# Two graph layers over 50,000 nodes: the order at the end of pass 3, whole masks and adds, a fifth result slot

## The chip, the cores and the metric

One Trainium2 chip, one of its cores. The metric is the device time of one execution in microseconds; the profile is a separate execution of the same program, recorded by the hardware profiler.

## What is computed

The reference, cut to what matters (N = 50,000 nodes, E = 25,000 edges sorted by `dst`, D = 96 features, 32 edge features, all float32):

```python
h = relu(layernorm(x))
# L0: two SAGE convolutions
h = relu(mean_aggr(h) @ Wl1.T + bl1 + h @ Wr1.T)
h = mean_aggr(h) @ Wl2.T + bl2 + h @ Wr2.T
x = x + h
# L1: gated messages
h = relu(layernorm(x))
e = concat([h[src], edge_attr])
m = gelu(e @ mW1 + mb1) @ mW2 + mb2
g = sigmoid(gelu(e @ gW1 + gb1) @ gW2 + gb2)
agg = segment_sum(m * g, dst)
u = gelu(concat([h, agg]) @ uW1 + ub1) @ uW2 + ub2
x = x + layernorm(h + u) * ln_g + ln_b
```

`mean_aggr(h)` is the segment sum of `h[src]` over `dst`, divided by the degree.

## The kernel before

A first block loads indices and weights (lines 246 to 315), a second one would sort the edges if they were not sorted (it only reads a flag here), and then come four passes, each a block of its own that starts behind a barrier of all engines: `first_pass` (first convolution), `second_pass` (second one), `third_pass` (messages, and the node part of the update) and `fourth_pass` (the rest of the update, second layer norm, output). Within a pass each engine has its own list of instructions, written out by hand in ticks, and semaphores alone tie the lists together. `ticks(count, (lag, part), ...)` (line 82) runs tick t by calling each part, in the order written, with t - lag; `at_lags` does the same for one function of several lags. An engine works through its list strictly in order, so an instruction that waits holds all behind it.

Nodes come in 49 tiles of 1,024 rows (128 partitions x T = 8 rows), edges in 49 units of 512 (Q = 4 groups of 128). Each pass handles in one tick one tile of nodes and one unit of edges, at different lags.

**First block.** SyncE issues six loads of indices, `dst` and biases, then waits for `s_const` and issues ten weight loads. ScalarE waits for `s_const` and issues eleven weight loads (line 263) and the copy of the edge attributes (line 264). GpSimd waits for the indices, gathers 128 rows of `x` into `same[:, 0, 0:D]` (line 278, semaphore `s_primed`), and then writes constants; the memset of `ones` raises `s_const`. Pass 1's VectorE waits for `s_primed` before `number_rows`.

**Passes 1 and 2.** GpSimd issues for each unit four indirect gathers of source rows (line 482) and four indirect scatters of results (line 487), 392 in a pass. In pass 1 VectorE writes for each unit the masks `same` (line 696) and `follows` (`mask_follows`, line 705: is this edge's `dst` that of the last edge of the group before), the latter with four instructions of 128 columns. In pass 2 VectorE adds the two halves of the rows, `add` (line 960, four instructions per tile in two calls of two) and `add_edges` (line 967, two per unit). `carry` (line 475) carries sums from group to group.

**Pass 3.** Per tick t, on VectorE (`step`): `gates` and `gate_messages` of unit t-4, `add_edges` and statistics of unit t, `add_rows` and statistics of tile t-4, `carry` of unit t-5, `copy_sums` of unit t-6 (line 1314, from PSUM bank OUT; then `result`), the inverse square roots, `shift_by`, and last `bias_rows` of tile t-5 (line 1250: adds `ln_b` to the kept `x1`, behind `rows_normed`). ScalarE's order: `normalize` (t-1), `copy_rows` first half (t-6), `gelus` (t-2), `normalize_rows` (t-5, line 1388) around `copy_cols`, `tanh` (t-3), `copy_rows` second half, `copy_row_cols` (line 1400). TensorE's order is in the listing below: `multiply_rows(n, 0)` (line 1528), `hide`, `message`, `turn`, `weigh` (line 1498), `aggregate`, `multiply_rows(n, 1)`, `turn_rows` (line 1512). `multiply_rows` and `weigh` share the bank OUT and take turns: each waits until the other's product has been copied out.

For the last six units, `u + 6 >= UNITS`, the order differs: `weigh` stands first in the tick, and `multiply_rows` (`ahead`) asks for one result more before its first half:

```python
ahead = n + 2 + ROWS_BEHIND >= UNITS
weighed = min(n + ROWS_BEHIND - 4 + (1 if ahead else h), UNITS)
```

The last KEPT = 10 tiles (n >= FIRST_KEPT = 39) are not written to memory: `x1`, `h2` and `before` of them stay in the SBUF region `same`, in place of masks that are no longer needed, and pass 4 reads them there. Tiles before 39 are stored by SyncE (`keep`), which waits for `rows_biased`. SyncE's `load` of a kept tile waits for `rows_turned` of the tile three before.

**Pass 4.** Tiles come in an order in which the 10 kept ones are spread among the 39 loaded ones. Per tile: VectorE adds (line 1664), TensorE transposes (1787) and multiplies (1803, 1806), VectorE takes statistics (1672), GpSimd the inverse root (1650), ScalarE normalizes into a result slot (1768, behind the store that last used the slot), VectorE multiplies by `ln_g` (1711) and adds `x1` (1719), SyncE stores (1637). There are four result slots, three in `work` and one, `free[0]`, in `same` behind the kept tiles; slot j % 4.

## Time and profile before

| | us |
|---|---|
| three timed runs, median (lowest, highest) | 1856.57 (1854.83, 1857.2) |
| the profiled execution's own time | 1851.35 |
| its span in the trace | 1849.7 |

| engine | busy us | share | instructions |
|---|---|---|---|
| TensorE, matmul | 1433.2 | 77% | 8976 |
| TensorE, weight load | 1159.2 | 63% | 8976 |
| VectorE | 1163.0 | 63% | 5423 |
| ScalarE | 1001.3 | 54% | 2550 |
| GpSimd | 1294.5 | 70% | 1240 |

The shares are means over four passes with different limits, so they say little by themselves. Pass 1 runs from about 14 to 531 us of the span, pass 2 from 533 to 1052, pass 3 from 1055 to 1595, pass 4 from 1597 to the end. In the rows below PE is TensorE, PEld its weight loads, DVE VectorE, ACT ScalarE, POOL GpSimd, SP SyncE; a q behind a name is the sequencer, which issues DMAs. A GpSimd indirect DMA counts as busy while it is being issued, not while its data moves.

### The profile page before, as it was taken

To read this page: it belongs to the slowest core of one execution; us is meant where nothing else is said; L and a number is where in the kernel's file an instruction comes from. 1 tells how busy PE (TensorE), PEld (TensorE's weight loads), DVE (VectorE), ACT (ScalarE), POOL (GpSimd) and SP (SyncE) were. 2 spreads that over 40 slices of the span, in tenths; PEclk is the share of its full clock that TensorE was granted. 3 is DMA by queue.
4 is the path that set the end of the run, shared out by engine and by line. 5 is a ranking of instruction groups with operands and counts; after the bars stand their busy time and mean duration, and the time that the engine had idled before them with its cause. 6 is when DMAs were issued, how large, how long until landed. Compare 5 with 4: busy or idle time off the path is not lost. (4 is left out here: it accounts for less than half of the span.)

```text
span 1849.7 us, 30895 instructions
## 1 busy us (share of the span) xinstructions
PE 1433.2 (77%) x8976; PEld 1159.2 (63%) x8976; DVE 1163.0 (63%) x5423; ACT 1001.3 (54%) x2550; POOL 1294.5 (70%) x1240
## 2 busy tenths in 40 slices
PE   3676888877748878786776479988998896788985
PEld 1565677755627767565565257777776775677774
DVE  2555777755504333233323289999998895499998
ACT  1555787755502222222222068878887783477776
POOL 5776777777777777777777777777777773344443
PEclk8677998897878878989889699999999997799998
DMA  8999999954349999986665257888788852489996
GB/s 230 257 259 268 280 276 253 254 145 128 86 155 288 287 293 308 321 262 209 191 211 161 63 168 259 272 264 266 263 271 256 253 168 66 176 333 360 364 373 239
DMA packets 377535, 441.09 MB, mean 238 GB/s; under 512 B 258876, under 2 KB 284732, under 8 KB 377304
## 3 DMA queue, kind: packets, MB, share of 16 engines
q1 hardware_dynamic: 326660, 343.08, 60.9%
q0 software_dynamic: 43936, 77.19, 14.5%
q10 hardware_dynamic: 6772, 18.83, 2.9%
q8 instruction: 75, 1.23, 0.3%
q14 instruction: 92, 0.75, 0.1%
HBM read 248.87 MB, written 193.42 MB: 239 GB/s over the span
## 5 line engine op out<-in xcount | busy, mean ns | idle before, releaser
L487 POOL DMA_INDIRECT third<-work,row_i x196 | 196.3, 1001 | 91.6 <-issue 57.6
L482 POOL DMA_INDIRECT work<-first,src_i x196 | 199.7, 1019 | 62.5 <-issue 57.6
L487 POOL DMA_INDIRECT second<-work,half_i x196 | 199.4, 1017 | 59.7 <-issue 58.2
L487 POOL DMA_INDIRECT first<-work,half_i x196 | 195.1, 995 | 65.0 <-issue 58.2
L482 POOL DMA_INDIRECT work<-second,src_i x196 | 192.3, 981 | 62.3 <-issue 58.2
L456 PE MATMUL psum<-ones,ident 128*128 128x512 f32 x350 | 173.3, 644 | 57.0 <-DVE work L1217 25.6
L774 ACT ACTIVATE work<-work,shift,rstd 128x96 f32<-128x96 f32 (+1 forms) x392 | 150.2, 456 | 113.0 <-DVE shift L743 113.0
L1650 POOL TENSOR_TENSOR rstd<-var_eps,minus_half 128x8 f32<-128x8 f32 x49 | 112.0, 2285 | 133.7 <-DVE var_eps L1694 133.7
L475 DVE SCALAR_TENSOR_TENSOR aggs<-follows,aggs,psum 97x128 f32<-97x128 uint8 x585 | 197.4, 337 | 1.7 <-PE psum L845 0.9
L1023 ACT ACTIVATE work<-psum 128x384 f32<-128x384 f32 (+1 forms) x98 | 45.4, 489 | 232.4 <-DMA second<-work 163.2
L482 POOL DMA_INDIRECT same<-in_x,src_i x128 | 128.1, 1001 | 45.9 <-issue 38.1
L1528 PE MATMUL psum<-uw1n,work 97*128 97x96 f32 (+1 forms) x784 | 114.6, 292 | 58.2 <-issue 28.3
L456 PEld LDWEIGHTS psum<-ones,ident 128*128 128x128 f32 x350 | 69.7, 209 | 131.2 <-issue 97.4
L1528 PEld LDWEIGHTS psum<-uw1n,work 97*128 97x128 f32 (+1 forms) x784 | 100.1, 200 | 77.8 <-issue 56.6
L967 DVE TENSOR_TENSOR work<-work 128x192 f32<-128x192 f32 x98 | 30.7, 354 | 185.7 <-DMA work<-first,src_i 185.7
L1054 PEld LDWEIGHTS psum<-wr,work 96*128 96x128 f32 (+1 forms) x784 | 122.4, 223 | 35.2 <-issue 16.9
L821 PE MATMUL psum<-ident,work 128*96 128x128 f32 (+1 forms) x392 | 62.5, 295 | 85.5 <-ACT work L774 85.5
L1051 PE MATMUL psum<-work,ident 128*128 128x384 f32 (+1 forms) x196 | 100.4, 600 | 30.7 <-ACT work L1023 30.7
L1768 ACT ACTIVATE work<-psum,shift,rstd 128x96 f32<-128x96 f32 (+1 forms) x296 | 99.4, 443 | 42.4 <-DMA out<-work 24.3
L1806 PEld LDWEIGHTS psum<-uw,work 97*128 97x128 f32 (+1 forms) x784 | 104.0, 193 | 26.9 <-issue 2.0
L1388 ACT ACTIVATE work<-work,shift,rstd 128x96 f32<-128x96 f32 x312 | 119.8, 462 | 0.0
L1054 PE MATMUL psum<-wr,work 96*128 96x96 f32 (+1 forms) x784 | 117.7, 301 | 0.0
(146 smaller groups left out, 3808.0 us busy)
## 6 DMA issues: line engine op xcount, KB each, us to landing
work<-in_x SPq DMA_DIRECT2D x96, 384.0 KB
work<-first SPq DMA_DIRECT2D x48, 768.0 KB
work<-second SPq DMA_DIRECT2D x39, 768.0 KB
first<-fill SPq DMA_DIRECT2D x25, 750.0 KB
second<-fill SPq DMA_DIRECT2D x25, 750.0 KB
third<-zeros SPq DMA_DIRECT2D x25, 750.0 KB
first<-work SPq DMA_DIRECT2D x48, 384.0 KB
second<-work SPq DMA_DIRECT2D x48, 384.0 KB
```

What stands on the lines that cost most here:

```text
L456: nc.tensor.matmul(by_tile(bank(7, 512)), ident[:, :], ones[:, :].rearrange("p (a i) -> p a i", a=1).broadcast_to([P, Q, P]), start=True, ...
L475: nc.vector.scalar_tensor_tensor(out=aggs[0:W, s, k * P:(k + 1) * P], in0=follows[0:W, u * Q + k, :], scalar=before, in1=bank(4 + s, 512)[ ...
L482: pool.indirect_dma_start(to[:, k, :], None, table, at).then_inc(done, 16)
L487: pool.indirect_dma_start(table, at, of[:, k, :], None).then_inc(done, 16)
L774: last = nc.scalar.activation(normed[0:p, s, k * D:(k + 1) * D], x_rows[0:p, s4, k * D:(k + 1) * D], ACT.Relu, bias=shift[0:p, s, k:k + 1] ...
L1051: nc.tensor.matmul(bank(2 + h, H * D)[0:p, :], ident[0:p, 0:p], x_rows[0:p, s, h * H * D:(h + 1) * H * D], start=True, stop=False)
L1054: last = nc.tensor.matmul(bank(2 + h, 512)[0:p, k * D:(k + 1) * D], cols[0:D, v % 4, k * P:k * P + p], wr2[:, :], start=False, stop=k == H ...
L1388: last = nc.scalar.activation(rows_in(n)[0:p, (T + k) * D:(T + k + 1) * D], rows_in(n)[0:p, k * D:(k + 1) * D], ACT.Relu, bias=shift[0:p, ...
L1528: last = nc.tensor.matmul(bank(OUT, 512)[0:p, k * D:(k + 1) * D], row_cols[0:W, h, k * P:k * P + p], uw1n[:, :], start=True, stop=True)
L1650: pool.tensor_tensor(rstd2[:, s, :], var_eps2[:, s, :], minus_half[:, :], ALU.pow)\
L1768: last = nc.scalar.activation(results[j % 4][0:p, t * D:(t + 1) * D], bank(OUT + (2 * j + h) % OUTS, H * D)[0:p, k * D:(k + 1) * D], ACT.I ...
L1806: last = nc.tensor.matmul(to[0:p, k * D:(k + 1) * D], cols[0:W, v % 4, k * P:k * P + p], uw2[:, :], start=False, stop=k == H - 1)
```

## The change

- The priming gather, `s_primed` and the waits on it are removed.
- `mask_follows` writes its four masks with one instruction of 4 x 128 columns; pass 2's `add` makes one instruction of its two (4 rows x 96), `add_edges` one of its two.
- Pass 3: TensorE keeps one order and one set of waits in all ticks (`ahead` is gone). `bias_rows` of kept tiles comes one tick later, at lag 6 instead of 5; tick 44 has none, tick 54 has one.
- Pass 4: five result slots instead of four, the fifth being `free[1]`; `% 4` becomes `% 5` for results and stores.

```diff
-                pool.wait_ge(s_edges, 48)
-                pool.indirect_dma_start(same[:, 0, 0:D], None, x, bass.IndirectOffsetOnAxis(ap=src_i[:, 0:1], axis=0))\
-                    .then_inc(s_primed, 16)
...
                     def mask_follows(u):
-                        for k in range(Q):
-                            here = line[:, u % 3, 1 + k * P:1 + (k + 1) * P]
-                            before = line[:, u % 3, k * P:k * P + 1]
-                            last = nc.vector.tensor_tensor(follows[:, u * Q + k, :], here,
-                                                           before.broadcast_to([P, P]), ALU.is_equal)
-                        last.then_inc(masked, 1)
+                        here = by_tile(line[:, u % 3, 1:1 + Q * P])
+                        before = by_tile(line[:, u % 3, 0:Q * P])[:, :, 0:1]
+                        nc.vector.tensor_tensor(follows[:, u * Q:(u + 1) * Q, :], here,
+                                                before.broadcast_to([P, Q, P]), ALU.is_equal).then_inc(masked, 1)
...
                     def add(n, h):
-                        for t in range(h * H, (h + 1) * H, 2):
-                            v = in_rows[0:p, s, :].rearrange("p (t d) -> p t d", t=T)[:, t:t + 2, :]
-                            last = nc.vector.tensor_tensor(v[:, :, 0:D], v[:, :, 0:D], v[:, :, D:2 * D], ALU.add)
-                        last.then_inc(added, 1)
+                        v = in_rows[0:p, s, :].rearrange("p (t d) -> p t d", t=T)[:, h * H:(h + 1) * H, :]
+                        nc.vector.tensor_tensor(v[:, :, 0:D], v[:, :, 0:D], v[:, :, D:2 * D],
+                                                ALU.add).then_inc(added, 1)
...
+                    def biased_at(t):
+
+                        soon, late = number(t, ROWS_BEHIND + 1), number(t, ROWS_BEHIND + 2)
+                        if soon is not None and soon < FIRST_KEPT:
+                            return soon
+                        return late if late is not None and late >= FIRST_KEPT else None
+
                     for t in range(UNITS + 6):
-                        step(t, number(t, 0), number(t, ROWS_BEHIND), number(t, ROWS_BEHIND + 1), number(t, 4), number(t, 5),
+                        step(t, number(t, 0), number(t, ROWS_BEHIND), biased_at(t), number(t, 4), number(t, 5),
                              number(t, 6))
...
-                        ahead = u + 6 >= UNITS
                         if u + 4 >= ROWS_BEHIND:
-                            pe.wait_ge(rows_copied, min(2 * (u + 4 - ROWS_BEHIND) + (0 if ahead else 1), 2 * STEPS))
+                            pe.wait_ge(rows_copied, min(2 * (u + 4 - ROWS_BEHIND) + 1, 2 * STEPS))
...
-                        ahead = n + 2 + ROWS_BEHIND >= UNITS
-                        weighed = min(n + ROWS_BEHIND - 4 + (1 if ahead else h), UNITS)
+                        weighed = min(n + ROWS_BEHIND - 4 + h, UNITS)
...
-                    ticks(UNITS, (6, lambda u: weigh(u) if u + 6 >= UNITS else None),
-                          (2 + behind, lambda n: multiply_rows(n, 0)), (2, hide), (3, message), (1, turn),
-                          (6, lambda u: weigh(u) if u + 6 < UNITS else None), (4, aggregate),
-                          (2 + behind, lambda n: multiply_rows(n, 1)), (1 + behind, turn_rows))
+                    ticks(UNITS, (2 + behind, lambda n: multiply_rows(n, 0)), (2, hide), (3, message), (1, turn),
+                          (6, weigh), (4, aggregate), (2 + behind, lambda n: multiply_rows(n, 1)),
+                          (1 + behind, turn_rows))
...
-            results = [result_rows[:, 0, :], result_rows[:, 1, :], result_rows[:, 2, :], free[0]]
+            results = [result_rows[:, 0, :], result_rows[:, 1, :], result_rows[:, 2, :], free[0], free[1]]
...
-                        if j >= 4:
-                            act.wait_ge(stored[j % 4], landed(order, j - 4, 4))
+                        if j >= 5:
+                            act.wait_ge(stored[j % 5], landed(order, j - 5, 5))
```

## Rows read from the trace of the kernel before

**Rows 1.** GpSimd's issues in 15:165, 165:505, 505:531, 534:1040: busy, mean ns, idle.

```profile
L487 POOL DMA_INDIRECT first<-work,half_i x3 | 3.3, 1085 | 6.2 <-DMA first<-fill 5.5 <-issue 0.6
...
L487 POOL DMA_INDIRECT first<-work,half_i x173 | 172.5, 997 | 52.7 <-issue 52.7
...
L487 POOL DMA_INDIRECT first<-work,half_i x21 | 20.3, 968 | 6.4 <-issue 5.2 <-DMA first<-work,half_i 0.9 <-DVE work L689 0.3
...
L482 POOL DMA_INDIRECT work<-first,src_i x196 | 199.7, 1019 | 62.5 <-issue 57.6 <-POOLq L114 3.0 <-ACT msgs L1005 1.8
```

**Rows 2.** Busy time by stretch, the five engines; then clock, DMA share, GB/s.

```profile
1512.00:1597.00 85.00, 59.50 (x357) 50.83 (x356) 48.43 (x230) 39.73 (x101) 39.91 (x41) 0.78 0.20 62
1597.00:1850.00 253.00, 205.36 (x1372) 171.34 (x1372) 230.77 (x834) 178.31 (x490) 111.95 (x49) 0.94 0.90 335
```

**Rows 3.** Timeline of the start: start us, length us, engine, line, instruction.

```profile
0.91 0.40 SPq L248 DMA_DIRECT2D src_i<-in_src  x1
...
3.64 0.42 SPq L253 DMA_DIRECT2D fill<-in_bl  x1
...
4.30 1.17 POOL L278 DMA_INDIRECT same<-in_x,src_i  x1 [3.69 <-DMA next_i<-in_dst]
...
6.12 0.40 ACTq L263 DMA_DIRECT2D wr<-in_Wr1t  x1
...
9.35 0.42 SPq L256 DMA_DIRECT2D lnb<-in_ln_b  x1
...
11.08 0.59 ACTq L264 DMA_DIRECT2D attr_sorted<-in_edge_attr  x1
...
15.05 1.01 POOL L482 DMA_INDIRECT same<-in_x,src_i  x1 [7.16 <-POOLq L340]
```

**Rows 4.** Timeline in passes 1 and 2: two GpSimd issues beside VectorE's runs.

```profile
71.00 1.83 POOL L482 DMA_INDIRECT same<-in_x,src_i  x1 [0.30 <-issue]
71.12 0.89 DVE L705 TENSOR_TENSOR follows<-work 128x128 uint8<-128x128 int32 x4
...
704.30 1.61 POOL L487 DMA_INDIRECT second<-work,half_i  x1 [0.30 <-issue]
704.43 0.62 DVE L960 TENSOR_TENSOR work<-work 128x192 f32<-128x192 f32 x2
```

**Rows 5.** Groups of VectorE in pass 2: count, busy us, mean ns, idle.

```profile
L960 DVE TENSOR_TENSOR work<-work 128x192 f32<-128x192 f32 x192 | 59.4, 351 | 43.5 <-DMA work<-first 43.5
...
L975 DVE TENSOR_TENSOR work<-psum,inv_deg 128x384 f32<-128x384 f32 x49 | 27.3, 557 | 132.4 <-DMA second<-work,half_i 67.4 <-PE psum L1075 64.8
```

**Rows 6.** Timeline of one tick of pass 3's body.

```profile
1512.04 0.55 DVE L1314 COPY work<-psum 128x384 f32<-128x384 f32 x1
...
1514.92 1.13 PE L1528 MATMUL psum<-uw1n,work 97*128 97x96 f32 x8 [0.25 <-ACT work L1400]
...
1519.78 1.03 PE L1498 MATMUL psum<-uw1e,aggs 96*128 96x96 f32 x8
...
1521.65 0.55 DVE L1314 COPY work<-psum 128x384 f32<-128x384 f32 x1
```

**Rows 7.** Timeline of pass 3's end.

```profile
1530.34 0.55 DVE L1314 COPY work<-psum 128x384 f32<-128x384 f32 x1
...
1531.04 1.99 PE L1528 MATMUL psum<-uw1n,work 97*128 97x96 f32 x8 [5.86 <-DVE work L1314]
...
1540.48 1.16 DVE L1250 TENSOR_TENSOR same<-same,lnb 128x192 f32<-128x192 f32 x4 [7.18 <-ACT same L1388]
...
1546.16 0.55 DVE L1314 COPY work<-psum 128x384 f32<-128x384 f32 x1
...
1581.25 0.55 DVE L1314 COPY work<-psum 128x384 f32<-128x384 f32 x1
...
1589.24 0.56 DVE L1314 COPY work<-psum 128x384 f32<-128x384 f32 x1 [1.52 <-PE psum L1498]
```

**Rows 8.** Timeline of pass 4, VectorE behind TensorE.

```profile
1714.71 0.76 DVE L1672 BATCH_NORM_STATS2 bn<-psum 128x6 f32<-128x96 f32 x4 [0.78 <-PE psum L1806]
```

More of the change, by code:

```diff
@@ L221, in gnn_kernel @@
         s_flag = sem("s_flag")
-        s_primed = sem("s_primed")
         flag_f = sb("flag_f", [P, 1])
@@ L662, in number_rows @@
                         done(nc.vector.tensor_scalar(half_i[:, :], b[:, :], 2.0, 1.0, ALU.mult, ALU.add))
-                    dve.wait_ge(s_primed, 16)
                     number_rows()
@@ L1592, in fourth_pass @@
             agg_in = [sem(f"u_agg{s}") for s in range(4)]
-            stored = [sem(f"u_stored{s}") for s in range(4)]
+            stored = [sem(f"u_stored{s}") for s in range(5)]
             ones_set = sem("u_ones")
@@ L1633, in store @@
                     def store(j):
-                        n, s = order[j], j % 4
+                        n, s = order[j], j % 5
                         sp.wait_ge(result, j + 1)
@@ L1639, in _ @@
                     ticks(STEPS, (0, load), (8, store))
-                    for s in range(4):
-                        sp.wait_ge(stored[s], landed(order, max(range(s, STEPS, 4)), 4))
+                    for s in range(5):
+                        sp.wait_ge(stored[s], landed(order, max(range(s, STEPS, 5)), 5))
                 @block.gpsimd
```

14 lines of the change are left out of this document (6 added, 8 removed).

## The prediction

> **What bounds the kernel now.** I read the page first, then the busy time by stretch, then GpSimd's groups and the timeline, pass by pass, because the four passes have different limits.
>
> The profiled execution took 1851.35 us, of which the trace spans 1849.7; the three timed runs have a median of 1856.57, 5.2 above it. I sum against 1851.35 and add the 5.2 back at the end.
>
> Passes 1 and 2 are bound by GpSimd's issue of indirect DMAs. In each there are 392 of them, one takes about 1 us, and in front of each are 0.3 us named "issue" (57.6 us for 196): the engine waited for nobody. Only 5.5 us of pass 1 are a real wait, for the fills of `first` ahead of the first scatter; pass 2 has hardly any after its first gather [rows 1]. So in these passes a microsecond less on GpSimd is a microsecond less of span, and VectorE, TensorE and ScalarE are off the path.
>
> In the body of pass 3 VectorE is full and one tick lasts as long as its instructions. At its end something else rules: from 1512 to 1597 us VectorE is busy 48.4 of 85 us, TensorE 59.5, GpSimd 39.9, and the granted clock is 0.78 [rows 2]. No engine is full: the engines wait for one another in a ring. Pass 4 is VectorE's: 230.8 of 253 us [rows 2].
>
> **The start: the priming gather goes.** GpSimd's gather needs `src_i`, starts at 4.30, ends at 5.47, and only then come the memsets behind which `s_const` stands. The weight loads of ScalarE's queue therefore start at 6.12 and its last issue (the copy of the edge attributes) ends at 11.67; SyncE's last weight load ends at 9.77. Pass 1's first gather goes out at 15.05, 3.4 us behind that 11.67 [rows 3]. Without the gather GpSimd can begin its memsets when SyncE begins, at 0.91; two short memsets and that of `ones` took 5.47 to 6.12, 0.65 us, so `s_const` comes at about 1.6. ScalarE's issues, 5.55 us long, end at 7.1. SyncE's first six loads end at 4.06, and its ten weight loads (6.12 to 9.77, 3.65 us) follow directly: 7.7. SyncE's queue is late next. 11.67 - 7.7 = 3.9 us gained, and GpSimd, which pass 1 hangs on, starts that much sooner. Bounds: the first indirect DMA of the execution took 1.17 us against 1.01 for pass 1's first, so moving "first" costs 0.2 in these rows; if the DMAs of the weights issue slower side by side, 2 are left; the top is 4.5. Pass 1's fill wait does not eat it, since fills and loads start sooner too. The two removed waits on `s_primed` had long been over. I take 3.9.
>
> **Whole masks and adds (147 + 98 + 49 instructions fewer).** Their VectorE time is worth nothing itself: it lies beside GpSimd's issues. But they touch the issues. At 71.00 us a gather took 1.83 us instead of 0.97; VectorE ran the four masks of `follows` back to back from 71.12 for 0.89 us. At 704.30 a scatter took 1.61; two adds ran from 704.43 for 0.62 [rows 4]. In both the issue ends 0.82 to 0.86 us after the run of VectorE: it reaches a point some 0.13 us in, is held until the run is over, and then does the rest. With VectorE idle, at pass 1's end, an issue takes 968 ns; in pass 2 the mean is 1019, in pass 1's middle 997 [rows 1]. So pass 2 loses (1019 - 968) x 392 = 20 us to holding; pass 1 behind its fill wait (997 - 968) x 173 = 5 us on its scatters, and I put 3 on the 88 gathers among them, 8 us together (what is lost before the fill wait is given back at it).
>
> Merged, an add over 384 elements takes about 0.56, as VectorE's 384-element product does, against 0.35 for each of the old ones and 0.62 for the overlapped pair [rows 5]; a mask over 512 about 0.70 by scaling that, against 0.89. A hold is hit in proportion to its length and lasts half of it, so the loss goes with the square: pass 2 keeps (0.56/0.62)^2 = 0.81 of 20 us, a gain of 3.9; in pass 1 I give the masks half of the 8 us (VectorE has other two-input work there), of which 1 - (0.70/0.89)^2 = 38% goes, 1.5 us. Bounds for both: a gain of 9, were the masks' and adds' loss to fall by twice as much, and a loss of 8, the case below where runs don't hold.
>
> The Trainium skill speaks against this edit, in "SBUF — State Buffer", section "Who interferes with whom": a VectorE instruction with two SBUF inputs contends with a GpSimd instruction that reads SBUF, and whoever is first has the port for the whole instruction. Taken as written, the port would come free after each short add, and one long instruction would hold it longer. The four masks above held the issue to the end of their gapless run, so here the merged form is the shorter hold; by the rule the sum would lose 8 us instead of gaining 5.4.
>
> **Pass 3's end.** Follow `copy_sums` (L1314), one per tick. In the body it runs at 1512.04 and 1521.65, a tick of 9.6 us; TensorE's `multiply_rows(n,0)` follows at 1514.92, with no wait on that same tick's result; hide, message and turn follow, and `weigh` at 1519.78, ending 1520.81 [rows 6]. So TensorE's ring is 8.8 us. From tick 49 on (`ahead`) it is another: `multiply_rows(n,0)` stands behind the same tick's `copy_sums`. At 1530.34 comes `copy_sums`, at 1531.04 the matmul, after 5.86 us idle; hide, ScalarE's gelus and its `normalize_rows` queue behind it in order, and VectorE's `bias_rows` waits 7.18 us for these, up to 1540.48; only then can VectorE reach the next `copy_sums` at 1546.16 [rows 7]. That is everything in series: 15.8 us for one tick. The six last copies stand at 1530.34 to 1589.24: 58.9 us for five ticks.
>
> The change cuts this ring twice: the old order asks only for the tick before, and for kept tiles `bias_rows` moves one tick back, where its ScalarE input is long done (nothing in pass 3 reads it; pass 4 does, behind a barrier). Tick 44 has no bias at all, worth up to 1.16 us since VectorE is full there; TensorE's ring of 8.8 under a 9.6 us tick lets about 0.8 through. The walk: copy 43 at 1529.5. VectorE's own tick without the wait is 15.82 - 7.18 = 8.64, TensorE's at most 8.8 and shrinking as hide and message run out. Copies 44, 45, 46 at about 1538.2, 1546.9, 1555.5. In the last two ticks VectorE has little to do, and TensorE's chain multiply, turn, copy, multiply, copy, weigh sets the pace; the old tail's last one took 1581.25 to 1589.24, 8.0 us at a partly low clock [rows 7]. So copies 47 and 48 at 1563.5 and 1571.5. Gain 17.8 us; what follows (four scatters, landing, barrier) moves along, and the one added bias behind copy 48 (1.16 us) lies beside the four scatters, 5 us. Bounds: both last ticks at full clock take 5.6 each, gain 22.5; all of the tail at the lower level, below.
>
> SyncE's loads of kept tiles wait for `rows_turned` of three tiles before; that comes sooner too, two ticks ahead of their use.
>
> **Pass 4's fifth slot.** ScalarE often waits there for a store to land, but VectorE, busy 230.8 / 49 = 4.71 us a tile, hides nearly all, and only twice does the stall reach it by over half a microsecond, 0.78 us at 1714.71 and the same pattern once before [rows 8]. These two make 1.5 us; I add 0.4 for shorter ones, 1.9 us; late next is VectorE itself, full. Bounds 0 (DMA share is 0.90, so a store may just land later) and 2.2.
>
> **Sum.** 3.9 + 1.5 + 3.9 + 17.8 + 1.9 = 29.0; 1851.35 - 29.0 = 1822.4, and against the timed median 1856.6 - 29.0 = 1827.6.
>
> **Rivals.**
> A. The port comes free after every instruction: holds go from two of 0.35 to one of 0.56, (0.56^2)/(2 x 0.35^2) = 1.27, +5 us in pass 2 and some +3 in pass 1. Total gain 29.0 - 5.4 - 8 = 15.6: 1841. Against it: the issue at 71.00 outlasted four masks, not one [rows 4]. 8%.
> B. The clock falls in pass 3's tail. A row-multiply took 1.99 us there against 1.13 in the body [rows 6, 7]. Stretched by that 1.76, TensorE's ring of 8.8 is 15.5 us in the first tick; I put 13 for the next (no turn) and 9.5 for the other three: copy 48 near 1586.5, the tail gains 2.7 instead of 17.8, all of it 13.9: 1842.7. For it: the 0.78 of [rows 2]. Against: the old tail idles TensorE for 5 to 6 us at a stretch, the new one for 2 or 3. 10%.
> C. Slower: the merged adds fall in step with GpSimd. They start when GpSimd's own gathers land, so they could meet an issue every time, at full length: 147 x 0.56 + 49 x 0.70 = 117 us against 28 now: with the other 23.6 still gained, 1856.6 - 23.6 + 89 = 1922 at worst. It decides once the holds reach 28 + 23.6 = 52 us, about 90 of the 196 merged instructions. Against it: today, in the same arrangement, the mean loss of 51 ns per issue is far from that. 4%.
> D. The tail change does nothing because `weigh`, now behind hide and message, is late by what the ring had cost; then 11.2 us remain, 1845.4, or with A as well about 3, near no change. The body, in this same order, ticks at 9.6, which speaks against it. 6%, of which 2% within 0.2%.
> Forecast: 72%.
>
> A difference under 0.2% (3.7 us) can't be told from no change. Range: 1815 (22.5 in the tail, 4.5 at the start, 9 from the holds) to 1845, which takes in A and B. Faster 0.94, same 0.02, slower 0.04.
>
> **What would show it.** Pass 1's first gather at 11 instead of 15.05. GpSimd's mean issue in pass 2 near 1009 ns, and no issue over 1.55 us; above 1019 means A or C. In pass 3's tail `copy_sums` about every 8.7 us, `bias_rows` with no wait in front, `multiply_rows` with none of 5 us; 16 us steps mean D, TensorE pieces of 2 us mean B. Pass 4: no VectorE wait behind a store. The prediction is wrong if the last `copy_sums` stands less than 10 us nearer to the start of its pass.

## The result and the profile after

The changed kernel takes 1826.68 us in the median of four runs (1824.6 to 1829.1); the kernel before took 1855.7 beside it (1849.11 to 1857.2). The ratio is 0.9851, with an interval of 0.9824 to 0.9878: 29.0 us faster. I had predicted 1827.6, a gain of 29.0, with a range of 1815 to 1845. The total came out as predicted, but not every term of it: the start and the masks together gave about half, and the first gather came at 17.45 where I had put it at 11. The interval allows a gain of 22.6 to 32.7 us, so the agreement to a tenth is luck.

The profiled execution took 1825.85 us (span 1824.2), 25.5 under the one before. Its ledger, read from the ends of GpSimd's indirect DMAs in the timeline:

| stretch | before | after | gained | predicted |
|---|---|---|---|---|
| pass 1, end of the last issue | 531.04 | 528.24 | 2.8 | 5.4 |
| pass 2, first gather to last scatter | 518.3 | 512.3 | 6.1 | 3.9 |
| pass 3, first gather to last scatter | 539.6 | 523.3 | 16.3 | 17.8 |
| last scatter to the end | 254.8 | 254.5 | 0.3 | 1.9 |

Busy time by stretch, after. The columns are those of [rows 2]; both stretches are about as long as theirs, the first being the 85 us up to one microsecond behind pass 3's last scatter.

```profile
1486.00:1571.00 85.00, 71.08 (x501) 61.47 (x499) 67.78 (x322) 57.77 (x145) 55.99 (x56) 0.90 0.32 100
1572.00:1824.00 252.00, 204.65 (x1372) 170.25 (x1372) 230.58 (x834) 178.66 (x490) 111.96 (x49) 0.95 0.91 336
```

Of the last 85 us VectorE now works 67.8 where it worked 48.4 [rows 2]: the engines wait less for each other. Pass 4 is still VectorE's, with 230.6 us of work in it.

The timeline of pass 3's end, after (start, length, engine, line, what stood in front):

```profile
1524.87 0.56 DVE L1304 COPY work<-psum 128x384 f32<-128x384 f32 x1 [0.16 <-PE psum L1494]
...
1527.69 1.16 DVE L1240 TENSOR_TENSOR same<-same,lnb 128x192 f32<-128x192 f32 x4
1527.75 1.13 PE L1523 MATMUL psum<-uw1n,work 97*128 97x96 f32 x8 [0.24 <-ACT work L1397]
...
1533.57 0.55 DVE L1304 COPY work<-psum 128x384 f32<-128x384 f32 x1
...
1540.57 2.00 PE L1494 MATMUL psum<-uw1e,aggs 96*128 96x96 f32 x8
...
1542.61 0.56 DVE L1304 COPY work<-psum 128x384 f32<-128x384 f32 x1 [0.49 <-PE psum L1494]
...
1551.09 0.55 DVE L1304 COPY work<-psum 128x384 f32<-128x384 f32 x1
...
1556.91 0.56 DVE L1304 COPY work<-psum 128x384 f32<-128x384 f32 x1 [0.84 <-PE psum L1494]
...
1563.94 0.56 DVE L1304 COPY work<-psum 128x384 f32<-128x384 f32 x1 [5.14 <-PE psum L1494]
```

Set beside [rows 7]: the first three steps of `copy_sums` take 8.5 to 9.0 us instead of 12 to 16, and the last two 5.8 and 7.0 instead of 7.3 and 8.0; `bias_rows` (L1240) has no wait in its brackets where 7.18 us stood; TensorE's `multiply_rows` waits 0.24 for ScalarE instead of 5.86 for VectorE's copy. Copies wait for TensorE for 0.49 and 0.84 us, and only the last one, when VectorE has run out of work, waits long (5.14).

The timeline of the start, after:

```profile
1.29 0.21 POOL L278 MEMSET ones<- 128x128 f32 x1
...
6.53 0.60 ACTq L263 DMA_DIRECT2D attr_sorted<-in_edge_attr  x1
...
7.41 0.48 SPq L255 DMA_DIRECT2D lnb<-in_ln_b  x1
...
11.26 11.03 SPq L242 DMA_DIRECT2D first<-fill  x2
...
17.45 1.19 POOL L477 DMA_INDIRECT same<-in_x,src_i  x1 [14.14 <-issue]
...
149.12 0.57 SPq L242 DMA_DIRECT2D first<-fill  x1
...
156.98 1.00 POOL L482 DMA_INDIRECT first<-work,half_i  x1 [0.55 <-DMA first<-fill]
```

The queues did as worked out: ScalarE's last issue ends at 7.13 instead of 11.67, SyncE's last weight load at 7.89 instead of 9.77 [rows 3], and SyncE's first load of pass 1 goes out at 10.36, where it stood at 14.34 before. GpSimd did not follow. It has nothing to do from 3.3 us on, yet its first gather goes out at 17.45, later than the 15.05 before.

Two groups of GpSimd in pass 2 (531 to 1040; busy, mean ns, idle), and one held issue, after:

```profile
L477 POOL DMA_INDIRECT work<-first,src_i x196 | 196.1, 1000 | 62.5 <-issue 58.2 <-POOLq L114 3.1 <-ACT msgs L995 0.9
L482 POOL DMA_INDIRECT second<-work,half_i x193 | 194.2, 1006 | 58.8 <-issue 57.6 <-DVE work L965 0.9 <-DMA second<-work,half_i 0.3
...
655.33 1.54 POOL L477 DMA_INDIRECT work<-first,src_i  x1 [0.30 <-issue]
655.50 0.55 DVE L951 TENSOR_TENSOR work<-work 128x384 f32<-128x384 f32 x1
```

The mean issue is 1000 ns where it was 1019 [rows 1], and the longest is 1.54 us where 1.61 stood beside two adds [rows 4]. The issue ends 0.82 us behind the end of the add, as it did before. This is the rule and not one case: 39 issues of pass 2 in this trace began 0.2 to 0.4 us behind the start of an add, and every one ended 0.82 to 0.87 us behind the end of that add.

### The profile page after: what moved, and what is told of

Read it like the earlier page. It is cut to its first block and busy times, and to the rows that moved or that the text cites. A ratio compares the mean times of both kernels' runs of the same rounds, so it can differ in the third digit from the quotient of the medians.

```text
span 1824.2 us, 30599 instructions
## 1 busy us (share of the span) xinstructions
PE 1424.3 (78%) x8976; PEld 1155.4 (63%) x8976; DVE 1140.7 (63%) x5129; ACT 1002.5 (55%) x2550; POOL 1289.2 (71%) x1239
## 3 DMA queue, kind: packets, MB, share of 16 engines
q10 hardware_dynamic: 6772, 18.83, 3.0%
## 5 line engine op out<-in xcount | busy, mean ns | idle before, releaser
L482 POOL DMA_INDIRECT second<-work,half_i x196 | 197.1, 1005 | 59.7 <-issue 58.2
L957 DVE TENSOR_TENSOR work<-work 128x384 f32<-128x384 f32 x49 | 27.4, 558 | 212.6 <-DMA work<-first,src_i 212.6
L813 PE MATMUL psum<-ident,work 128*96 128x128 f32 (+1 forms) x392 | 64.1, 299 | 76.1 <-ACT work L766 76.1
L1029 PE MATMUL psum<-ident,work 128*96 128x128 f32 (+1 forms) x392 | 63.7, 309 | 72.3 <-DVE work L951 71.2
```

The costliest lines, as they stand in the source:

```text
L482: pool.indirect_dma_start(table, at, of[:, k, :], None).then_inc(done, 16)
```

## Experiments: the parts one by one

Each of these is the kernel before with one part of the change.

**Pass 3's old order alone.** TensorE keeps one order and one set of waits; `bias_rows` stays where it was.

```diff
-                        ahead = u + 6 >= UNITS
...
-                            pe.wait_ge(rows_copied, min(2 * (u + 4 - ROWS_BEHIND) + (0 if ahead else 1), 2 * STEPS))
+                            pe.wait_ge(rows_copied, min(2 * (u + 4 - ROWS_BEHIND) + 1, 2 * STEPS))
...
-                        ahead = n + 2 + ROWS_BEHIND >= UNITS
-                        weighed = min(n + ROWS_BEHIND - 4 + (1 if ahead else h), UNITS)
+                        weighed = min(n + ROWS_BEHIND - 4 + h, UNITS)
...
-                    ticks(UNITS, (6, lambda u: weigh(u) if u + 6 >= UNITS else None),
-                          (2 + behind, lambda n: multiply_rows(n, 0)), (2, hide), (3, message), (1, turn),
-                          (6, lambda u: weigh(u) if u + 6 < UNITS else None), (4, aggregate),
-                          (2 + behind, lambda n: multiply_rows(n, 1)), (1 + behind, turn_rows))
+                    ticks(UNITS, (2 + behind, lambda n: multiply_rows(n, 0)), (2, hide), (3, message), (1, turn),
+                          (6, weigh), (4, aggregate), (2 + behind, lambda n: multiply_rows(n, 1)),
+                          (1 + behind, turn_rows))
```

> The kernel before with one part of the change: TensorE keeps one order in all ticks of pass 3; bias_rows stays at lag 5. Theory 'the order made the ring': the multiply no longer waits for the same tick's copy of the sums, ScalarE reaches its normalizing in time, and bias_rows finds it done; the six last copies of the sums then take about 42 to 45 us instead of 58.9, and the run is 14 to 16 us faster than the kernel before. Rival 'both cuts are needed': bias_rows still waits several us for ScalarE in each tick; the copies take 50 us or more, a gain under 9 us.

Measured: 1832.5 us against 1854.54, ratio 0.9885 (0.9851 to 0.992), so 22.0 us. The first and the last of the copies 43 to 48, and a `bias_rows` between them, stand so in its timeline:

```profile
1527.84 0.56 DVE L1314 COPY work<-psum 128x384 f32<-128x384 f32 x1 [0.49 <-PE psum L1497]
...
1539.10 1.15 DVE L1250 TENSOR_TENSOR same<-same,lnb 128x192 f32<-128x192 f32 x4
...
1568.52 0.56 DVE L1314 COPY work<-psum 128x384 f32<-128x384 f32 x1 [4.26 <-PE psum L1497]
```

The copies take 40.7 us instead of 58.9, which is 18.2 fewer, and pass 3 lasts 522.5. `bias_rows` stays where it was and waits only once in these ticks, 0.79 us in the last. By the median the gain is more than the 14 to 16 us that I had expected, but its four runs lie between 1828.3 and 1840.1. This one part of the six carries about three quarters of the gain.

**`bias_rows` one tick later, alone.**

```diff
-                        step(t, number(t, 0), number(t, ROWS_BEHIND), number(t, ROWS_BEHIND + 1), number(t, 4), number(t, 5),
+                        step(t, number(t, 0), number(t, ROWS_BEHIND), biased_at(t), number(t, 4), number(t, 5),
```

> The kernel before with one part of the change: bias_rows of kept tiles one tick later, TensorE's order as before. Theory 'the order made the ring': VectorE no longer waits in bias_rows, but TensorE's next weigh stands behind turn_rows, which still waits for ScalarE behind the gelus; ticks fall from 15.8 to about 12 us, a gain of 6 to 9 us, VectorE now waiting at the copy of the sums. Rival 'the bias made the ring': ticks near 9 us, a gain of 15 us or more. Third: nothing moves, because TensorE alone sets the tick.

Measured: 1854.06 us, ratio 0.9984 (0.9961 to 1.0008). The copies 43 to 48 take 56.3 us, 2.6 fewer; I had expected 6 to 9. The timeline of this kernel's end of pass 3:

```profile
1534.06 0.55 DVE L1314 COPY work<-psum 128x384 f32<-128x384 f32 x1
...
1534.75 1.99 PE L1534 MATMUL psum<-uw1n,work 97*128 97x96 f32 x8 [5.32 <-DVE work L1314]
...
1536.78 0.49 ACT L1414 ACTIVATE same<-psum 128x384 f32<-128x384 f32 x1 [6.14 <-PE psum L1534]
...
1536.94 1.16 DVE L1250 TENSOR_TENSOR same<-same,lnb 128x192 f32<-128x192 f32 x4
...
1544.88 0.17 DVE L1298 TENSOR_SCALAR gate<-gate 128x4 f32<-128x4 f32 x1 [6.79 <-ACT gate L1437]
...
1549.50 0.55 DVE L1314 COPY work<-psum 128x384 f32<-128x384 f32 x1
```

`bias_rows` (L1250) has lost its wait, but the ring is whole: TensorE waits 5.32 us for the same tick's copy, ScalarE 6.14 for TensorE, and VectorE now waits 6.79 at its next ScalarE input, the gate (L1298). The wait had only been the first of several with one cause. The order has to be cut; with it cut, moving the bias adds nothing that can be told from the spread (40.7 against 39.1 to 41.0 in the seven executions with both).

**Whole adds alone.**

```diff
-                        for t in range(h * H, (h + 1) * H, 2):
-                            v = in_rows[0:p, s, :].rearrange("p (t d) -> p t d", t=T)[:, t:t + 2, :]
-                            last = nc.vector.tensor_tensor(v[:, :, 0:D], v[:, :, 0:D], v[:, :, D:2 * D], ALU.add)
-                        last.then_inc(added, 1)
+                        v = in_rows[0:p, s, :].rearrange("p (t d) -> p t d", t=T)[:, h * H:(h + 1) * H, :]
+                        nc.vector.tensor_tensor(v[:, :, 0:D], v[:, :, 0:D], v[:, :, D:2 * D],
+                                                ALU.add).then_inc(added, 1)
...
-                        for q in range(0, Q, 2):
-                            v = by_tile(edge_rows[:, u % 4, :])[:, q:q + 2, :]
-                            last = nc.vector.tensor_tensor(v[:, :, 0:D], v[:, :, 0:D], v[:, :, D:2 * D], ALU.add)
-                        last.then_inc(edge_added, 1)
+                        v = by_tile(edge_rows[:, u % 4, :])
+                        nc.vector.tensor_tensor(v[:, :, 0:D], v[:, :, 0:D], v[:, :, D:2 * D],
+                                                ALU.add).then_inc(edge_added, 1)
```

> The kernel before with one part of the change: pass 2's adds as whole instructions (384 columns instead of two of 192). Theory 'a gapless run of VectorE holds GpSimd's issue to its end': mean issue in pass 2 falls from 1019 ns to 1000 to 1010, the pass by 4 to 6 us, no issue above 1.55 us. Rival 'each instruction holds for itself': mean issue rises to 1030 or more, pass 2 becomes some 5 us longer. Rival 'holds are chance': mean within 3 ns of 1019.

Measured: 1852.75 us, ratio 0.9987 (0.9968 to 1.0007): 1.8 us, not distinguishable from nothing by the clock. But pass 2 lasts 513.2 us with a mean issue of 1005 ns. One thing I had expected did not come: I had said that no issue would exceed 1.55 us, and the longest takes 1.61, beside a single add.

```profile
731.21 1.61 POOL L482 DMA_INDIRECT work<-first,src_i  x1 [0.30 <-issue]
731.41 0.55 DVE L959 TENSOR_TENSOR work<-work 128x384 f32<-128x384 f32 x1
```

The add begins 0.20 us behind the issue here, not 0.13, and still holds it; the issue ends 0.86 us behind it. A part of 4 us is better read from its pass than from the total, and over all kernels of this study it can be: see below.

**Whole masks alone.**

```diff
-                        for k in range(Q):
-                            here = line[:, u % 3, 1 + k * P:1 + (k + 1) * P]
-                            before = line[:, u % 3, k * P:k * P + 1]
-                            last = nc.vector.tensor_tensor(follows[:, u * Q + k, :], here,
-                                                           before.broadcast_to([P, P]), ALU.is_equal)
-                        last.then_inc(masked, 1)
+                        here = by_tile(line[:, u % 3, 1:1 + Q * P])
+                        before = by_tile(line[:, u % 3, 0:Q * P])[:, :, 0:1]
+                        nc.vector.tensor_tensor(follows[:, u * Q:(u + 1) * Q, :], here,
+                                                before.broadcast_to([P, Q, P]), ALU.is_equal).then_inc(masked, 1)
```

> The kernel before with one edit alone: pass 1's second masks as one instruction over 128x512 in place of four over 128x128. Theory (my forecast): the run of 2.8 us of VectorE becomes shorter, the longest issues of GpSimd in pass 1's body fall from 1.83 to about 1.65 us, the mean by about 4 ns over 392 issues, so 1.5 us less. Rival, which the runs so far speak for: the mean issue of pass 1 stays between 990 and 1006 ns whatever the masks, its end is set by the DMA engines and by the fills, and the time is that of before within 0.2%.

Measured: 1853.57 us against 1855.03, ratio 0.9993 (0.9978 to 1.0007). Pass 1's mean issue is 994 ns and its end 531.15, as before. The longest issues are 1.85 and 1.84 us, no shorter than before's 1.83, so this one profile does not show the fall that I expected. Over 14 profiles the mean issue of pass 1 is 990 to 1006 ns with whole masks (eight) and 990 to 1004 with four (six). No effect of the masks can be resolved.

**Five result slots alone** (`% 4` becomes `% 5`, the fifth being `free[1]`).

> The kernel before with one part of the change: five result slots in pass 4. Theory: ScalarE's waits for landed stores vanish and with them VectorE's two stalls of 0.8 us; pass 4 is 1.5 to 2 us shorter from its first load to its end, if its first ticks are as before. Rival: the loads in front get slower by what the stores gain (DMA share 0.90 and more), so the pass's length stays within 0.5 us, as it did between the profiles before and after (254.8 and 254.5 us from the last scatter to the end), and the reason is then in the first ticks or in the loads, which the two stretches tell apart.

Measured: 1852.86 us, ratio 0.9985 (0.9971 to 0.9999). ScalarE's normalize group in pass 4 (1620 to 1800), first in the kernel before, where it is L1768:

```profile
L1768 ACT ACTIVATE work<-psum,shift,rstd 128x96 f32<-128x96 f32 x227 | 76.3, 444 | 32.5 <-DMA out<-work 22.1 <-DVE shift L1703 10.3
```

and with five slots alone:

```profile
L1768 ACT ACTIVATE work<-psum,shift,rstd 128x96 f32<-128x96 f32 x182 | 61.3, 443 | 23.5 <-DVE shift L1703 23.5
```

The 22.1 us of waits for stores are gone, and the idle time that stays is a wait for VectorE: ScalarE has merely moved from one wait to the next, and the span gains only what had reached VectorE. From the third tile's statistics to the end, four slots took 229.5 to 234.4 us in six profiles (mean 231.6), five took 229.65 to 229.93 in eight (mean 229.8): 1.8 us, and the spread is gone as well. (Two of the six with four slots took no longer than those with five, so it is the mean that gains.)

**No priming gather, alone.**

```diff
-                pool.wait_ge(s_edges, 48)
-                pool.indirect_dma_start(same[:, 0, 0:D], None, x, bass.IndirectOffsetOnAxis(ap=src_i[:, 0:1], axis=0))\
-                    .then_inc(s_primed, 16)
```

> The kernel before without the priming gather and its waits. The trace of the changed kernel shows pass 1's first gather at 17.45, 7.2 us after GpSimd came through the barrier at 10.24, where before the change it was 0.8 us. Theory 'the first gather of the execution has a start-up of some 6 us, which the priming had hidden': here too it goes out near 17.4; the memory side of pass 1 still starts 4 us sooner, so the wait for the fills is gone, and pass 1 ends 2 to 4 us sooner than the 530 to 534 of the profiles of the kernel before. Rival 'the gap belongs to the other edits': the gather goes out at 11 and pass 1 ends 4 us sooner with the wait for fills kept.

Measured: 1857.44 us against 1858.86, ratio 0.9999 (0.9983 to 1.0015). The first gather goes out at 17.09, no wait for the fills stands in GpSimd's way, and pass 1 ends at 529.68, 1.4 us sooner than in the profile before; I had expected 2 to 4. Six profiles with the priming gather in its old place end pass 1 at 529.15 to 534.14 (mean 531.4), so this one lies within their spread. The interval of the ratio takes in 1.

By the medians the six parts give 22.0 + 0.5 + 1.8 + 1.5 + 1.7 + 1.4 = 28.9 us, and the whole change 29.0. Each small one is uncertain by 2 to 3 us and the first by more, so the close agreement is luck; but nothing large is left for an interaction between the parts.

## Experiments: the start, and what holds pass 1

**Priming later.** The kernel after, with the priming gather put back, but behind the memset of `ones`, so that the weight loads don't wait for it.

```diff
                 pool.wait_ge(s_const, 1)
+                pool.wait_ge(s_edges, 48)
+                pool.indirect_dma_start(same[:, 0, 0:D], None, x, bass.IndirectOffsetOnAxis(ap=src_i[:, 0:1], axis=0))\
+                    .then_inc(s_primed, 16)
                 done(pool.memset(zeros[:, :], 0.0))
```

> The changed kernel with the priming gather put back, but behind the memset of ones, so that the weight loads go out as early as in the changed kernel. Theory 'start-up': pass 1's first gather goes out near 11 instead of 17.45, but a wait of about 5 us for the fills of `first` comes back in front of the first scatter, and pass 1 ends within 1.5 us of the changed kernel's 528.2. Rival 'GpSimd alone bounds pass 1's start': no wait for fills, and pass 1 ends 5 to 6 us sooner.

Measured: 1825.11 us, ratio 0.9814 (0.9783 to 0.9845), whose interval overlaps that of the kernel after. Its first gather and its first scatters (timeline, then GpSimd's group from 10 to 165 us):

```profile
11.24 1.01 POOL L482 DMA_INDIRECT same<-in_x,src_i  x1 [3.04 <-POOLq L340]
...
L487 POOL DMA_INDIRECT first<-work,half_i x7 | 7.1, 1018 | 5.4 <-DMA first<-fill 3.5 <-issue 1.8
```

The first gather goes out at 11.24, which is what I had predicted for the change, and pass 1 ends at 528.17 all the same (528.24 after, and 529.32 and 530.60 in the two other profiles with the same pass 1). The 6.2 us come back as two waits, 3.04 for ScalarE's messages at 148 and 3.53 for the fills at 156. So the first gather was not on the path; what the DMA engines still had to deliver was.

**Three fills per tick** instead of two, on top of that.

```diff
-                        for c in range(2 * n, min(2 * n + 2, FILLS)):
+                        for c in range(3 * n, min(3 * n + 3, FILLS)):
```

> As the run before (priming gather behind the memset of ones), and SyncE issues three fills of `first` per tick instead of two, so that they are done by tick 8 instead of 12. Theory: the first gather near 11, no wait for fills, pass 1 ends 4 to 6 us sooner than the changed kernel's 528.2, the whole 0.2 to 0.3% faster than the changed kernel (about 1822 against 1827 us). Rival: the fills push the loads of x back, the first scatters wait for results instead (VectorE's product), and pass 1 ends as in the changed kernel or later.

Measured: 1844.23 us, ratio 0.9934 (0.9908 to 0.9959), 19 us slower than with two. Pass 1 ends at 546.77. GpSimd's gather group, 15 to 531 us:

```profile
L482 POOL DMA_INDIRECT same<-in_x,src_i x125 | 122.6, 981 | 63.6 <-issue 36.3 <-ACT msgs L784 27.3
```

The fill wait is gone, and 27.3 us of waits for ScalarE's messages stand in its place. My reading is that the fills went ahead of the loads of `x` in a stretch in which the DMA engines have no room (their share is 0.96 over the first 150 us of the kernel after). With no bandwidth free, an order of issue only chooses who is late. The way out is fewer bytes in that stretch.

**The copy of the edge attributes moved**, in the kernel after with the priming gather put back as above: it goes out of the first block into SyncE's queue, at the 30th tick of pass 1. Only pass 3 reads it. This form, and the last one below, hold for edges that come sorted.

```diff
-                act.dma_start(attr_sorted.rearrange("(p a) n -> p (a n)", p=P),
-                              edge_attr.rearrange("(p a) n -> p (a n)", p=P)).then_inc(s_attr, 16)
...
+                        if n == 30:
+                            sp.dma_start(attr_sorted.rearrange("(p a) n -> p (a n)", p=P),
+                                         edge_attr.rearrange("(p a) n -> p (a n)", p=P)).then_inc(s_attr, 16)
```

> The kernel after, with the priming gather put back behind the memset of the ones (as in the run that primes later) and the DMA that copies the edge attributes (issued by ScalarE in the first block) moved to SyncE's queue of pass 1, at its 30th group of four row tiles; this form holds for edges that come sorted. Theory, that pass 1 with an early first gather is held by the DMA engines (busy 9 tenths up to 400 us) and by the fills of the first table in them: with 6.4 MB gone from the stretch before the fills land, the first scatter finds its fills landed, no wait of 3 us or more stands in GpSimd's indirect DMAs of the pass, its last issue ends near 522 (528.2 in the kernel after and in the run that primes later), and the time is about 6 us under that of the kernel after. Rival, that the pass goes at GpSimd's own pace of 998 ns an issue and the fills wait for SyncE's issue order and not for bandwidth: the fill waits stay, the pass ends at 526 to 529, and the time is that of the kernel after. Second rival, that the copy collides with what stands at 300 us of pass 1: no fill wait, but the mean issue there longer, the end again near 528.

Measured: 1820.0 us against 1855.03, ratio 0.9816 (0.9791 to 0.984). Its timeline:

```profile
11.10 1.00 POOL L479 DMA_INDIRECT same<-in_x,src_i  x1 [3.06 <-POOLq L338]
...
11.53 4.60 SPq L243 DMA_DIRECT2D first<-fill  x2
...
138.51 0.57 SPq L243 DMA_DIRECT2D first<-fill  x1
...
147.39 1.34 POOL L484 DMA_INDIRECT first<-work,half_i  x1 [0.30 <-issue]
```

The first two fills are issued in 4.60 us instead of 11.03, the last goes out at 138.51 instead of 149.12, and the first scatter has no wait: it comes straight behind the gathers ahead of it. Pass 1 ends at 518.20, 10.0 us sooner than after and than the run that only primes later, and 4 sooner than the theory's 522. (The copy is 3.2 MB in the profile's count, which falls from 18.83 to 15.62 MB on ScalarE's queue; my 6.4 counted its reading and its writing.)

**The kernel after again**, on the same chip.

> The kernel after, unchanged, beside the two others on one chip, for a comparison with them and for a second profile of it. Expected, by the parts as measured one by one: ratio 0.985, pass 2 in 512 to 516 us, its longest issues 1.54 to 1.61 us, the tail's copies 43 to 48 in 39 to 41 us. If pass 2 stands at 518 or more, the gain of the merged additions was the spread between two executions.

Measured: 1822.92 us, ratio 0.9837 (0.9808 to 0.9866); pass 1 ends at 529.32, pass 2 lasts 513.3 with a longest issue of 1.55 us, copies 43 to 48 take 39.7. All as expected. Copy and priming together are then worth 11.1 us at the end of pass 1 in two traces, but only 2.9 us between two medians whose intervals overlap.

**The copy moved, and no priming gather.**

> The kernel after with only the copy of the edge attributes moved into pass 1 (30th group of SyncE's loop), and without any priming gather; holds for edges that come sorted. It tells apart what moved pass 1's end from 528.24 to 518.20 when both edits were made. Theory, that the DMA engines' load before the fills set it and the first gather's time does not: first gather at 17 to 18, no fill wait, the last issue again at 518 to 521, the time within 0.2% of the run with both edits. Rival, that both are needed, since GpSimd then goes at its own pace from its first gather: the end later by the 6.3 us that the first gather is later, at 524 to 525. Second rival, that the pass with the late gather is held by something else: the end stays at 528.

Measured: 1819.52 us against 1855.9, ratio 0.9808 (0.9783 to 0.9833). Here I was surprised:

```profile
11.25 3.79 SPq L242 DMA_DIRECT2D first<-fill  x2
...
12.72 1.19 POOL L474 DMA_INDIRECT same<-in_x,src_i  x1 [9.42 <-issue]
```

Without any priming the first gather goes out at 12.72, not at 17 to 18. The unprimed start had been long because the copy was under way. Pass 1 ends at 522.06, between what theory and rival had said (518 to 521, 524 to 525). So moving the copy counts by itself: 6.2 us (528.24 to 522.06), with 528.2 to 530.6 in the four profiles of the changed kernel that leave it in the first block, at two fills a tick. Priming on top would be another 3.9 (518.20), but that is one execution against one, it is more than the 1.6 that the first gather comes sooner, and profiles with the same pass 1 differ by up to 5.0; whether priming adds anything here stays open. By the median this is the fastest kernel of the study, 36.4 us under before, with the one that also primes at 35.0 and the kernel after at 29.0 and 32.1 in its two measurements. That these two forms beat the kernel after is likely; the overlapping intervals don't settle it, nor why the medians show less than the end of pass 1 does.

## Experiment: are runs held, or instructions?

Rival A said that GpSimd's port comes free after every VectorE instruction, the forecast that it is held to the end of a gapless run. Both explain a longest issue of 1.54 us beside one add of 0.55. So I took the kernel after and cut each add, those of `add_edges` too, into four of 96 columns: shorter instructions, but a longer run.

```diff
-                        v = in_rows[0:p, s, :].rearrange("p (t d) -> p t d", t=T)[:, h * H:(h + 1) * H, :]
-                        nc.vector.tensor_tensor(v[:, :, 0:D], v[:, :, 0:D], v[:, :, D:2 * D],
-                                                ALU.add).then_inc(added, 1)
+                        for t in range(h * H, (h + 1) * H):
+                            v = in_rows[0:p, s, :].rearrange("p (t d) -> p t d", t=T)[:, t:t + 1, :]
+                            last = nc.vector.tensor_tensor(v[:, :, 0:D], v[:, :, 0:D], v[:, :, D:2 * D], ALU.add)
+                        last.then_inc(added, 1)
```

> The changed kernel with pass 2's adds cut the other way: four gapless instructions of 96 columns where it has one of 384. Such a run lasts about 0.8 us against 0.55 for the whole one and 0.62 for the old pair. Theory 'the run holds the issue': some issues of 1.65 to 1.8 us appear, mean issue in pass 2 above the 1014 to 1022 ns of the pairs, 1030 to 1050, pass 2 some 10 us or more longer than the changed kernel's 512.3. Rival 'each instruction holds for itself, 0.25 us': no issue above 1.3 us, mean 985 to 1000, pass 2 no longer than 512.

Measured: 1836.93 us, ratio 0.9904 (0.9874 to 0.9935), 11.8 us above the run that primes later (1825.11, same chip), of which pass 2 is 523.4 - 515.5 = 7.9; the rest is spread or the priming, which this kernel doesn't have. Groups and a held issue of this kernel in pass 2:

```profile
L952 DVE TENSOR_TENSOR work<-work 128x96 f32<-128x96 f32 x384 | 72.9, 254 | 37.2 <-DMA work<-first 37.2
...
L482 POOL DMA_INDIRECT second<-work,half_i x183 | 190.5, 1041 | 55.8 <-issue 55.2 <-DVE work L967 0.6
...
944.32 1.80 POOL L482 DMA_INDIRECT second<-work,half_i  x1 [0.30 <-issue]
944.52 0.76 DVE L952 TENSOR_TENSOR work<-work 128x96 f32<-128x96 f32 x4
```

No instruction is longer than 0.26 us, but the issue took 1.80: it ends 0.84 behind the end of the run of 0.76, just as in [rows 4]. At 545.00, where adds of several calls follow one another without a gap from 543.72 to 547.92, an issue took 3.74 and again ended 0.82 behind them. The four-masks row of [rows 4] had said it, and this run shows it: what counts is the run. Its instructions overlap (four of 0.25 in 0.76 us), so the next has begun before the one ahead of it ends; what two adds with a real gap between them would do was not tried.

All 14 profiles by the form of pass 2's adds; the last column has the longest issue of each profile:

| adds | executions | pass 2, us | mean issue, ns | longest issue, us |
|---|---|---|---|---|
| one of 384 columns | 7 | 512.3 to 515.5, mean 513.9 | 1003 to 1011 | 1.54 to 1.61 |
| two of 192 | 6 | 516.6 to 520.0, mean 518.6 | 1014 to 1022 | 1.62 to 1.66, once 1.85 |
| four of 96 | 1 | 523.4 | 1031 | 3.74, next 1.80 |

The groups' passes and means don't overlap. The 1.85 stood beside adds of several calls in one run. Whole adds are worth 518.6 - 513.9 = 4.7 us, against 3.9 predicted; the 6.1 of the first two traces was partly spread.

## Why the prediction was right, and where not

**What bounds each pass: right but for pass 1.** Pass 2 followed GpSimd's issues, pass 3's end its ring, pass 4 VectorE. Pass 1 does not follow GpSimd's issues up to its first scatter: a first gather 6.2 us sooner left its end where it was.

**Pass 3's end: right in mechanism and size.** I put copies 43 and 48 at 1529.5 and 1571.5, 42.0 apart; they were 39.1 apart in the trace after and 39.9 in the mean of seven, against 58.9 before. The steps were not quite mine: the first three took 26.2 us where I had 26.0, the last two 12.9 where I had 16.0. From the first copy to copy 43 the pass took 425.9 in those seven and 425.3 in the seven others, whose `bias_rows` or order is the old one, so its 0.8 for tick 44 can't be seen. Measured from the first gather of the pass, the last copy came 534.0 - 517.6 = 16.4 us nearer in the traces of the kernels before and after, where I had said that under 10 would refute me; over the profiles pass 3 lasts 522.7 with the whole new tail (seven) and 540.9 with the whole old one (five), 18.2 us less. Cutting the ring twice was one cut too many in my account: the order alone gives all that can be seen (522.5).

**Rival B: its sign came, its cost did not.** I wrote that TensorE pieces of 2 us would mean B. They are there: `weigh` at 1540.57 took 2.00, and the granted clock from 1524 to 1572 is 0.80. But the copies around it stand 9.04 and 8.48 apart, because VectorE's own work takes about 8.5 us of each tick and TensorE's longer pieces find room beside it; one wait of 0.49 is all that came through. B's arithmetic stretched TensorE's whole ring of 8.8 us by 1.76. But the pieces were long only from about 1540 to 1546 and again near the end (L1494 took 2.00 at 1561.90). That the ring now closes one tick later, and so leaves VectorE more room, is my reading of the order; no run forces the lower level on the whole tail. Of the rivals' sums one is wrong: D together with A gives 11.2 - 13.4, so 2.2 us slower, and not "about 3". Likewise the terms that I named for the low end of the range, with 2.2 for the slot, give 1818.4 and not 1815.

**Adds: right, slightly low.** 4.7 us against 3.9. Taking the loss with the square of the run (0.81 of it kept) fits one against two: mean issues of 1007 and 1019 over the 968 of an undisturbed one leave 39 of 51 ns, 0.77. For four it is too steep: (0.76/0.62) squared would be 77 ns, and 63 were measured, nearer to the plain ratio. So the square was a useful direction, not a law. The Trainium skill, in "SBUF — State Buffer", section "Who interferes with whom", calls the port pair that VectorE and GpSimd share an exclusive lock, and with VectorE in a two-port mode whoever issues first has it for the whole instruction. These traces show GpSimd's issue held over the gapless run, at 1.80 us with instructions of 0.25.

**Masks: not seen.** The 1.5 us rested on a share of the holds that I gave to them by guess. Even if the holds fall, what pass 1 loses ahead of its fill wait costs nothing.

**Fifth slot: right.** 1.8 us in the mean against 1.9. In the traces of the kernels before and after alone it would have looked like 0.3, since pass 4's first tile came 1.4 us later after its first load (10.83 and 12.24).

**The start: the failed step.** The sum had 3.9 us, 11.67 (the end of ScalarE's last issue) less 7.7 (the end of SyncE's), with "SyncE's queue is late next", and then let GpSimd start that much sooner. The queues kept to it: the barrier opened 4.0 us sooner. Two things behind it were wrong. First, GpSimd's own first indirect DMA was late next: 17.45 instead of 11. The removed gather had been hiding that, in a block in which it had time. The row that warned stood in [rows 3], the priming gather of 1.17 us against 1.01 for a later one, and I priced the move of "first" at those 0.2 us. An issue's length doesn't hold what comes in front of it. Second, I wrote that the fill wait would not eat the gain, as the fills start sooner too. They start 3.9 us sooner (11.26 against 15.2 in the timeline of before) but the last one is issued 2.6 sooner (149.12 against 151.71), since the DMA engines are full up to there and the copy of the attributes is among their work. The run that primes later shows it: with the first gather at 11.24 the pass still ends at 528.17. The two errors didn't add, because GpSimd had slack up to the fills.

**The sum: luck in the last 2 us.** Over all profiles pass 1 ends 2.0 us sooner (531.4 in the mean of the six with the old start, 529.4 in the three with the pass 1 of the kernel after) instead of 5.4 with the masks. With 4.7 from the adds, 18.2 from pass 3 and 1.8 from the slot that is 26.7, and the traces of the kernels before and after give 25.5. The 29.0 of the medians lies 2.3 above that, within the interval, and the same kernel gained 32.1 the second time. So the total agrees although less than half of one term of it came.

## What to carry to other kernels

When a wait sits in a ring of in-order engines, ask what edge closes the ring; moving the instruction that shows the wait (here `bias_rows`) only moves the wait to the next input from the same engine. Before removing work that "does nothing", look at what it may have been doing early and in whose shade, and price that from a run without it. And where DMA is full, don't reorder transfers: look for one that is needed only much later, and issue it there.

## What the runs showed of the hardware

- The first indirect DMA of an execution costs GpSimd time that no instruction shows. Through the barrier near 10.2 us (SyncE's first load of pass 1 is issued at 10.36), it came at 11.10 to 11.24 when an earlier one had been made (three executions), at 12.72 when none had (one), and at 16.83 to 17.60 when none had and the 3.2 MB copy was under way (four). The Trainium skill, in "GPSIMD Engine Reference", section "2.1 Instruction dispatch", tells of a code load of about 6 us, with no instruction in the profile, at the first call of a freshly loaded kernel. The 6.2 us between 11.24 and 17.45 are of that size; the 1.6 us between 11.10 and 12.72, with the copy moved away, are not, so here the size changed with the copy. Nor is a load of code seen: behind the barrier the traces have two transfers of 8 KB each in the instruction queue whether the gather was primed (14.77 and 15.24, behind the first gather) or not (15.04 and 15.06, ahead of it). What the wait is stays open.
- A gapless run of VectorE instructions with both inputs in SBUF holds an indirect DMA issue of GpSimd to its end: 1.54 us beside a run of 0.55, 1.80 beside 0.76, 3.74 beside several calls' adds. The `carry` that follows an add at once, with one tensor input in SBUF (beside a column of scalars) and one in PSUM, does not prolong the hold: in 38 of the 39 cases of the trace after it stands there, and the issue ends 0.82 to 0.87 us behind the add all the same.
- TensorE at the lower of its clock levels (pieces of 2.00 us where 1.1 is usual) lengthened a tick whose limit was VectorE by 0.5 us at most.
